# Softmax maxima split by GpSimd instead of VectorE, and P.V of two head groups normalised together, in an attention and mixture-of-experts kernel

## The chip, the cores and the metric

The kernel runs on one core of a Trainium2 chip. The core has TensorE (PE), VectorE (DVE), ScalarE (ACT), GpSimd (POOL) and SyncE (SP), each with its own queue of instructions that it works off in order. They meet through semaphores. What counts is the time of one execution on the device, in microseconds.

## What is computed

The reference is one post-norm layer: causal attention of 16 heads of width 8 over 8 batches of 512 tokens, a layer norm, a mixture of 14 experts of which each token takes two, and another layer norm. The part around the change is this:

```
scores = einsum('bnqd,bnkd->bnqk', Q, K) * scale
scores = where(causal, scores, -inf)
attn   = softmax(scores, axis=-1)
out    = einsum('bnqk,bnkd->bnqd', attn, V)
x      = layernorm(x + out @ Wo.T + bo)
```

## The kernel before, in words

The attention part walks over 8 batches (`b`), and in each over four rounds (`c` = 0 to 3, `NG`). A round serves a group of four heads and has ten steps (`k`, `NBANK`). The four engines that compute each have a loop `body(b, odd)` with these same rounds and steps, written out by hand, so the order of work on every engine is fixed by the tables of steps (`MISC`, `UNIT_AT`, `PV_AT`, `SCATTER_AT`, ...) and nothing is reordered at run time.

For a head group three things go on, spread over four rounds:

- **Maxima, two rounds ahead.** In round `c` TensorE makes masked scores of group `c + 2` (`score_unit`, L985 and L998) into two alternating pairs of PSUM banks. VectorE takes their negated row maxima (`reduce_unit`, L1349) at steps 1, 3, 5, 7 and 9, and after the last one `split_maxima` makes them into two bfloat16 parts, a rounded one and the rest, which a third instruction turns from columns to rows (L1374, L1376, L1382). In the next round, at step 3 (`M_AT`), ScalarE issues two transfers (L853) that put the two parts as rows 6 and 7 into the stacked queries `qst`, so that the maximum is subtracted within the next matmul.
- **Probabilities, in the group's own round.** At each step TensorE makes a bank of transposed scores (`score_bank`, L951), alternating over two banks, and waits for the exponential of two banks earlier. ScalarE takes the exponential of the bank (`exp_bank`, L808). ScalarE's queue is in order: if it waits at step 3 for the maxima of the next group, then its exponential of step 3 of this group stands behind that wait.
- **P.V, one round later.** TensorE multiplies the probabilities with `vst`, the values with a column of ones behind each head's 8, in PSUM bank 6 (`ps_o`, L1037). Two rounds after the group's own, at step 0 (`OT_AT`), VectorE turns that bank, takes the reciprocal of the sums and multiplies (`normalise`, L1358, L1360, L1362), and after the fourth group turns all of it once more (L1368) for the output projection.

GpSimd masks the probabilities (L691, six per round, three behind the exponentials of steps 0 to 4 and three behind those of steps 5 to 9). Between them it has the scatters of the tokens of two batches ago (`send`, L751), two after the second masks of round 0, one after the first and one after the second masks of round 1, two after the first and two after the second of round 2. In the last batch they stand as 2 after the second masks of round 0, then 3 and 3 in round 1. In round 1 it also computes the reciprocal spread of the layer norm (L669 to L675), ahead of the second masks, for which it waits for VectorE's statistics (L1417). At the end of round 2 it writes the tokens' numbers (`place_ids`, L731, L734). After the attention comes the experts' part, on all engines.

## Time and profile before

| | |
|---|---|
| median of 3 runs | 552.31 us (551.79 to 553.13) |
| the profiled execution | 552.37 us, its span 550.6 us |
| PE busy | 433.3 us (79%) |
| DVE busy | 387.1 us (70%) |
| ACT busy | 327.4 us (59%) |
| POOL busy | 277.3 us (50%) |
| chain that ended last | PE 47%, ACT 15%, issue 11%, DVE 8%, POOL 2% |

The profiled execution's time is its span and 1.77 us around it. The busy times are sums over the whole span, in which the attention takes the first two thirds. The chain is followed back from the last instruction to what released each step, and shows which engine's work set the time and where.

### The profile page before, as it was taken

The numbers are of one execution on the slowest core, as the hardware profiler recorded it, in microseconds if no ns is written. First come the engines' busy times: TensorE is split into PE (matmuls) and PEld (weight loads), VectorE is DVE, ScalarE is ACT, GpSimd is POOL, SyncE is SP. The second block draws the span as 40 slices with busy tenths as digits, with TensorE's granted clock in tenths as the row PEclk, the third lists the DMA queues.
The fourth block names the chain that finished last, engine by engine and source line by source line (L and its number), as shares of the span: only waits on it lengthen the run. The fifth ranks groups of instructions, "written<-read, shape, count | busy, mean of one in ns | idle before, by whom it ended". The sixth has DMA issues, their size and how long they took to land.

```text
span 550.6 us, 20536 instructions
## 1 busy us (share of the span) xinstructions
PE 433.3 (79%) x8282; PEld 282.0 (51%) x8282; DVE 387.1 (70%) x1042; ACT 327.4 (59%) x778; POOL 277.3 (50%) x443
## 2 busy tenths in 40 slices
PE   7789998988987998898888877388466867787870
PEld 2355454544544454454454443147465767677870
DVE  6878799988988788988888877347734444452082
ACT  5286767766766756856756646256445666665045
POOL 6022324457357247347347455605656565565364
PEclk9899999999999999999999896789779899887996
DMA  6556686443443444444433210121433322220463
GB/s 183 168 153 183 207 264 186 151 126 108 156 132 99 146 116 121 151 120 123 145 103 117 63 42 23 59 60 50 128 94 104 81 78 69 69 66 29 143 203 114
DMA packets 77501, 65.18 MB, mean 118 GB/s; under 512 B 12102, under 2 KB 71757, under 8 KB 77408
## 3 DMA queue, kind: packets, MB, share of 16 engines
q1 hardware_dynamic: 68240, 55.01, 33.6%
q0 software_dynamic: 4512, 8.54, 4.9%
q8 instruction: 66, 1.08, 0.8%
q10 hardware_dynamic: 4656, 0.34, 0.6%
q14 instruction: 27, 0.22, 0.1%
HBM read 36.88 MB, written 25.46 MB: 113 GB/s over the span
## 4 chain that ended last, share of the span: by engine, by line
PE 47%; ACT 15%; issue 11%; DVE 8%; another core or an unknown queue 8%; DMA 5%; ACTq 3%; POOL 2%; SPq 0%; DVEq 0%; POOLq 0%
PE psum L951 15%; ACT probs L808 10%; PE psum L1037 10%; PE psum L1192 7%; PE psum L1209 6%; PE psum L985 6%; DVE nmax L1349 3%; ACTq L853 3%; DMA experts<-o_dram 3%; PE psum L1184 2%; DMA qst<-nmrows 1%; PE psum L998 1%; ACT xr L940 1%; DVE w_cur L1592 1%
## 5 line engine op out<-in xcount | busy, mean ns | idle before, releaser
L808 ACT ACTIVATE probs<-psum 128x512 f32<-128x512 f32 x320 | 183.0, 597 | 100.1 <-PE psum L951 70.8
L1349 DVE TENSOR_REDUCE nmax<-psum 128x2 f32<-128x1024 f32 (+7 forms) x256 | 181.4, 748 | 35.7 <-PE psum L998 28.7
L691 POOL TENSOR_SCALAR_AFFINE_SELECT probs<-probs 128x512 f32<-128x512 f32 x186 | 85.6, 487 | 140.9 <-ACT probs L808 139.9
L951 PE MATMUL psum<-qst,kst 128*32 128x512 bf16 (+3 forms) x2048 | 130.3, 309 | 30.8 <-ACT probs L808 14.6
L759 POOL DMA_INDIRECT o_dram<-probs,xs x77 | 77.6, 1008 | 65.8 <-DVE probs L1582 43.2
L985 PE MATMUL psum<-kst,qst 128*32 128x448 bf16 (+7 forms) x2048 | 104.1, 290 | 7.4 <-issue 3.0
L951 PEld LDWEIGHTS psum<-qst,kst 128*32 128x32 bf16 x2048 | 46.6, 97 | 90.2 <-ACT probs L808 47.0
L1037 PE MATMUL psum<-probs,vst 128*32 128x512 f32 (+3 forms) x1024 | 89.5, 457 | 0.0
L998 PE MATMUL psum<-bmask,bident 128*32 128x64 bf16 (+2 forms) x1280 | 68.4, 200 | 4.0 <-issue 4.0
L985 PEld LDWEIGHTS psum<-kst,qst 128*32 128x32 bf16 x2048 | 49.3, 98 | 29.4 <-issue 10.9
L998 PEld LDWEIGHTS psum<-bmask,bident 128*32 128x32 bf16 x1280 | 36.2, 98 | 17.7 <-issue 5.4
L1037 PEld LDWEIGHTS psum<-probs,vst 128*32 128x32 f32 x1024 | 31.4, 115 | 18.5 <-issue 15.4
L1192 PE MATMUL psum<-xsT,kst 128*128 128x128 f32 x148 | 25.8, 301 | 15.6 <-issue 12.3
L906 ACT ACTIVATE xsT<-psum 128x128 f32<-128x128 f32 x77 | 22.1, 289 | 26.8 <-PE psum L1184 10.3
L1192 PE MATMUL psum<-xsT,w_cur 128*128 128x128 f32 x160 | 29.7, 317 | 8.6 <-issue 6.0
L914 ACT ACTIVATE hT_sb<-psum,w_cur 128x128 f32<-128x128 f32 x80 | 25.3, 374 | 15.7 <-PE psum L1192 9.5
L1582 DVE TENSOR_TENSOR probs<-psum,w_cur 128x128 f32<-128x128 f32 x40 | 11.5, 287 | 32.6 <-PE psum L1209 16.8
L914 ACT ACTIVATE hT_sb<-psum,kst 128x128 f32<-128x128 f32 x74 | 23.6, 379 | 16.0 <-remote 12.3
L1192 PEld LDWEIGHTS psum<-xsT,w_cur 128*128 128x128 f32 x160 | 25.5, 227 | 10.5 <-issue 10.1
L1192 PEld LDWEIGHTS psum<-xsT,kst 128*128 128x128 f32 x148 | 21.7, 210 | 17.9 <-issue 17.9
L1209 PE MATMUL psum<-w_cur,hT_sb 128*128 128x128 f32 x160 | 26.4, 291 | 2.6 <-issue 1.8
L1582 DVE TENSOR_TENSOR probs<-psum,kst 128x128 f32<-128x128 f32 x37 | 10.6, 287 | 24.8 <-PE psum L1209 14.8
(220 smaller groups left out, 686.8 us busy)
## 6 DMA issues: line engine op xcount, KB each, us to landing
kst<-dk SPq DMA_DIRECT2D x62, 128.0 KB, 3.0
qst<-dq SPq DMA_DIRECT2D x31, 256.0 KB, 3.3
xs<-xs_dram SPq DMA_DIRECT2D x77, 66.0 KB
experts<-o_dram SPq DMA_DIRECT2D x7, 512.0 KB, 4.8
dk<-k SPq DMA_DIRECT2D x7, 384.0 KB, 2.5
dq<-q SPq DMA_DIRECT2D x7, 384.0 KB
xT_sb<-in_xT SPq DMA_DIRECT2D x8, 256.0 KB
xTv_sb<-in_xT SPq DMA_DIRECT2D x8, 256.0 KB, 3.6
```

What stands on the lines that cost most here:

```text
L691: pool.affine_select(out=view, in_=view, compare_op=ALU.is_ge, fill=0.0, base=0, pattern=[[0, view.shape[1]], [1, P]], channel_multiplier= ...
L759: pool.indirect_dma_start(o_dram, bass.IndirectOffsetOnAxis(xs[:, u, D:D + 1].bitcast(I32), 0), y_sb[:, u, :], None, bounds_check=TOPK * N ...
L808: act.activation(probs[:, c % 2, p, kk * T:(kk + 1) * T], ps_t[:, k % 2, :], ACT.Exp, scale=SCALE).then_inc(S["exp_done"], 1)
L906: act.activation(xsT[:, j % RING, :], psum[:, j % 2, 0:P], ACT.Copy).then_inc(S["xsT_copied"], 1)
L914: last = act.activation(hT_sb[:, j % RING, P * ch:P * ch + P], psum[:, 2 + j % 2, P * ch:P * ch + P], ACT.Gelu, bias=expert(j)[:, B1_AT + ...
L951: last = pe.matmul(out[32 * g:32 * g + 32], stationary[:, 32 * g:32 * g + 32], moving, skip_group_check=True, **flags)
L985: pe.matmul(bank[32 * g:32 * g + 32, at:at + w], qst[:, c, e, first:first + STRIP], kst[:, c, h, e, 0:w], start=(at == 0), stop=False, ski ...
L998: last = pe.matmul(diag_blocks[32 * g:32 * g + 32], bident[:, 0:STRIP], bmask[:, 0:len(UNIT_PARTS[u]), 0:masked], start=False, stop=True, ...
L1037: last = pe.matmul(ps_o[32 * g:32 * g + 32, P * j:T], vst[:, j, 4 * c + g, :], probs[:, c % 2, g // 2, at:at + w], start=(j == 0), stop=(j ...
L1192: last = pe.matmul(psum[:, 2 + first % 2, P * ch:P * ch + P], expert(first)[:, P * ch:P * ch + P], xsT[:, first % RING, :], start=True, st ...
L1209: last = pe.matmul(y_bank(second), hT_sb[:, second % RING, P * ch:P * ch + P], expert(second)[:, W2_AT + P * ch:W2_AT + P * ch + D], start ...
L1349: last = dve.tensor_reduce(nmax[:, c, 2 * t:2 * t + 2], ps[:, :, at:at + TWO * (t + 1)], AX.X, ALU.max, negate=True)
```

## The change

The two small VectorE instructions that split the maxima are dropped. VectorE turns the maxima as they are, in float32 with zero columns between them, into a new tile `nmt`, and GpSimd makes the rounded part and the rest out of that, at the head of each of its rounds. ScalarE's transfers wait for the second of these (`m_split`) in place of VectorE's turn (`m_turned`). The tile `vst` has 16 columns of zeros ahead of each head's values, so that P.V of an even group fills rows 0 to 8 of each 32 and that of an odd group adds into rows 16 to 24 of the same bank. `normalise` then runs once for two groups, only in odd rounds.

```diff
-        vst = sb("vst", [P, NQ, H, 32])
-        nmax = sb("nmax", [P, NG, 16])
-
-        nmq = sb("nmq", [P, 2, 32], BF16)
-        nmrows = sb("nmrows", [P, 2, 32], BF16)
+        vst = sb("vst", [P, NQ, H, 48])
+        nmax = sb("nmax", [P, NG, 16, 2])
+
+        nmt = sb("nmt", [P, 2, 32])
+        nmrows = sb("nmrows", [P, 2, 2, 32], BF16)
...
-        rz = sb("rz", [P, TB])
+        rz = sb("rz", [P, TB, 2])
...
+                    if live(ahead(b, c, 1)[0]):
+                        split_maxima(*ahead(b, c, 1))
...
+            def split_maxima(b, c):
+
+                n = b * NG + c
+                pool.wait_ge(S["m_turned"], n + 1)
+                if not (n < 2):
+
+                    pool.wait_ge(S["m_rows"], 32 * (n - 1))
+                rows = nmrows[:, c % 2]
+                pool.tensor_copy(rows[:, 0, :], nmt[:, c % 2, :]).then_inc(S["m_split"], 1)
+                pool.wait_ge(S["m_split"], 2 * n + 1)
+                pool.tensor_tensor(rows[:, 1, :], nmt[:, c % 2, :], rows[:, 0, :], ALU.subtract
+                                   ).then_inc(S["m_split"], 1)
...
-                act.activation(vst[:, first:first + 2, :, 0:HD],
+                act.activation(vst[:, first:first + 2, :, 16:16 + HD],
...
-                            act.wait_ge(S["m_turned"], n + 1)
+                            act.wait_ge(S["m_split"], 2 * (n + 1))
                             for part_of in range(2):
                                 act.dma_start(qst[6 + part_of:P:64, oc, :, :].rearrange("h e (s r) -> h e s r", r=STRIP),
-                                              nmrows[part_of:P:2, oc % 2, :]).then_inc(S["m_rows"], 16)
+                                              nmrows[0:P:2, oc % 2, part_of, :]).then_inc(S["m_rows"], 16)
...
-                    if n >= 1:
-                        pe.wait_ge(drained["ot"], n)
+                    if c % 2 == 0 and n >= 2:
+                        pe.wait_ge(drained["ot"], n // 2)
...
-                        last = pe.matmul(ps_o[32 * g:32 * g + 32, P * j:T], vst[:, j, 4 * c + g, :],
-                                         probs[:, c % 2, g // 2, at:at + w], start=(j == 0), stop=(j == 2),
-                                         skip_group_check=True)
+                        own = 16 - 16 * (c % 2)
+                        last = pe.matmul(ps_o[32 * g:32 * g + 32, P * j:T], vst[:, j, 4 * c + g, own:own + 32],
+                                         probs[:, c % 2, g // 2, at:at + w], start=(j == 0 and c % 2 == 0),
+                                         stop=(j == 2 and c % 2 == 1), skip_group_check=True)
...
+            dve.memset(nmax[:], 0.0)
...
-            dve.memset(vst[:, :, :, HD + 1:32], 0.0).then_inc(S["const_ready"], 1)
-            dve.memset(vst[:, :, :, HD:HD + 1], 1.0).then_inc(S["const_ready"], 1)
+            dve.memset(vst[:, :, :, 0:16], 0.0)
+            dve.memset(vst[:, :, :, 16 + HD + 1:48], 0.0).then_inc(S["const_ready"], 1)
+            dve.memset(vst[:, :, :, 16 + HD:16 + HD + 1], 1.0).then_inc(S["const_ready"], 1)
...
-                n = b * NG + c
-                dve.wait_ge(S["pv_filled"], n + 1)
-                if not (n < 1):
-                    dve.wait_ge(S["o_ready"], n)
+                pairs = (b * NG + c) // 2
+                dve.wait_ge(S["pv_filled"], b * NG + c + 1)
+                if not (pairs < 1):
+                    dve.wait_ge(S["o_ready"], pairs)
                 dve.transpose(ov[:].rearrange("p n w -> p (n w)"), ps_o).then_inc(drained["ot"], 1)
-                dve.wait_ge(drained["ot"], n + 1)
-                dve.reciprocal(rz[:].unsqueeze(2), ov[:, :, HD:HD + 1]).then_inc(S["rz_ready"], 1)
-                dve.wait_ge(S["rz_ready"], n + 1)
-                dve.tensor_tensor(o_sb[:, :, HD * c:HD * c + HD], ov[:, :, 0:HD],
-                                  rz[:].unsqueeze(2).to_broadcast([P, TB, HD]), ALU.mult).then_inc(S["o_ready"], 1)
+                dve.wait_ge(drained["ot"], pairs + 1)
+                halves = ov[:].rearrange("p n (two w) -> p n two w", two=2)
+                dve.reciprocal(rz[:].unsqueeze(3), halves[:, :, :, HD:HD + 1]).then_inc(S["rz_ready"], 1)
+                dve.wait_ge(S["rz_ready"], pairs + 1)
+                first = HD * (c - 1)
+                dve.tensor_tensor(o_sb[:, :, first:first + 2 * HD].rearrange("p n (two d) -> p n two d", two=2),
+                                  halves[:, :, :, 0:HD], rz[:].unsqueeze(3).to_broadcast([P, TB, 2, HD]), ALU.mult
+                                  ).then_inc(S["o_ready"], 1)
                 if c == NG - 1:
                     if not (b == 0):
                         dve.wait_ge(filled["wob"], b)
-                    dve.wait_ge(S["o_ready"], n + 1)
+                    dve.wait_ge(S["o_ready"], pairs + 1)
                     dve.transpose(onT_sb[:], o_sb[:].rearrange("p n w -> p (n w)")).then_inc(drained["on"], 1)
...
-            def split_maxima(b, c):
+            def turn_maxima(b, c):
                 n = b * NG + c
                 dve.wait_ge(S["s_reduced"], NUNIT * (n + 1))
-                split = nmq[:, c % 2, :].rearrange("p (s two) -> p two s", two=2)
-                dve.tensor_copy(split[:, 0, :], nmax[:, c, :]).then_inc(S["m_high"], 1)
-                dve.wait_ge(S["m_high"], n + 1)
-                dve.tensor_tensor(split[:, 1, :], nmax[:, c, :], split[:, 0, :], ALU.subtract
-                                  ).then_inc(S["m_split"], 1)
-                dve.wait_ge(S["m_split"], n + 1)
                 if not (n < 2):
 
-                    dve.wait_ge(S["m_rows"], 32 * (n - 1))
-                dve.transpose(nmrows[:, c % 2, :], nmq[:, c % 2, :]).then_inc(S["m_turned"], 1)
+                    dve.wait_ge(S["m_split"], 2 * (n - 1))
+                dve.transpose(nmt[:, c % 2, :], nmax[:, c, :, :].rearrange("p s two -> p (s two)")
+                              ).then_inc(S["m_turned"], 1)
...
-                                split_maxima(sb_, sc_)
-                        if k == OT_AT and live(ahead(b, c, -2)[0]):
+                                turn_maxima(sb_, sc_)
+                        if k == OT_AT and live(ahead(b, c, -2)[0]) and c % 2 == 1:
```

How the instructions move is seen at two places on GpSimd and one on VectorE. The first is GpSimd in round 1 of batch 2 and the start of round 2, from the spread of the layer norm on, before:

```order
L669 TENSOR_SCALAR vpe<-mv 128x4
L670 TENSOR_SCALAR moff<-mv 128x4
L672 TENSOR_TENSOR rstd<-vpe,mhalf 128x4
L675 TENSOR_TENSOR moff<-moff,rstd 128x4
L691 AFFINE_SELECT probs<-probs 128x4x128
L691 AFFINE_SELECT probs<-probs 128x2x128 x2
L751 DMA xs_dram<-x_even_first,pos 59264x132
L691 AFFINE_SELECT probs<-probs 128x4x128
L691 AFFINE_SELECT probs<-probs 128x2x128 x2
L751 DMA xs_dram<-x_even_second,pos 59264x132 x2
```

and now:

```order
L669 TENSOR_SCALAR vpe<-mv 128x4
L670 TENSOR_SCALAR moff<-mv 128x4
L672 TENSOR_TENSOR rstd<-vpe,mhalf 128x4
L675 TENSOR_TENSOR moff<-moff,rstd 128x4
L693 AFFINE_SELECT probs<-probs 128x4x128
L693 AFFINE_SELECT probs<-probs 128x2x128 x2
L766 DMA xs_dram<-x_even_first,pos 59264x132
L723 CAST nmrows<-nmt 128x32
L725 TENSOR_TENSOR nmrows<-nmt,nmrows 128x32
L693 AFFINE_SELECT probs<-probs 128x4x128
L693 AFFINE_SELECT probs<-probs 128x2x128 x2
L766 DMA xs_dram<-x_even_second,pos 59264x132 x2
```

The split of the maxima (the two rows that write `nmrows`) stands behind the spread, the three masks and the scatter, and ahead of the masks of round 2. The second place is GpSimd at the end of round 2 of batch 2, before:

```order
L691 AFFINE_SELECT probs<-probs 128x4x128
L691 AFFINE_SELECT probs<-probs 128x2x128 x2
L751 DMA xs_dram<-x_even_second,pos 59264x132 x2
L731 CAST x_odd_first<-slot 128x4
L731 CAST x_odd_second<-slot 128x4
L734 TENSOR_SCALAR slot<-slot 128x8
L691 AFFINE_SELECT probs<-probs 128x4x128
L691 AFFINE_SELECT probs<-probs 128x2x128 x2
```

and now:

```order
L693 AFFINE_SELECT probs<-probs 128x4x128
L693 AFFINE_SELECT probs<-probs 128x2x128 x2
L766 DMA xs_dram<-x_even_second,pos 59264x132 x2
L746 CAST x_odd_first<-slot 128x4
L746 CAST x_odd_second<-slot 128x4
L749 TENSOR_SCALAR slot<-slot 128x8
L723 CAST nmrows<-nmt 128x32
L725 TENSOR_TENSOR nmrows<-nmt,nmrows 128x32
L693 AFFINE_SELECT probs<-probs 128x4x128
L693 AFFINE_SELECT probs<-probs 128x2x128 x2
```

Here the split stands behind the three masks, two scatters and the three instructions that write the tokens' numbers. The third place is VectorE at the end of round 1 of batch 2 and the start of round 2, before:

```order
L1417 BN_AGGR mv<-st 128x2 x4
L1445 TENSOR_TENSOR y_lg<-y_lg,bo_lg 128x56
L1349 TENSOR_REDUCE nmax<-psum 128x2
L1374 CAST nmq<-nmax 128x16
L1376 TENSOR_TENSOR nmq<-nmax,nmq 128x16
L1382 STREAM_TRANSPOSE nmrows<-nmq 128x32
L1358 STREAM_TRANSPOSE ov<-psum 128x512
L1360 RECIPROCAL rz<-ov 128x16
L1362 TENSOR_TENSOR o_sb<-ov,rz 128x16x8
```

and now:

```order
L1433 BN_AGGR mv<-st 128x2 x4
L1461 TENSOR_TENSOR y_lg<-y_lg,bo_lg 128x56
L1367 TENSOR_REDUCE nmax<-psum 128x2
L1397 STREAM_TRANSPOSE nmt<-nmax 128x32
L1367 TENSOR_REDUCE nmax<-psum 128x2
```

Of the three instructions of the split one is left, and the normalisation, which stood at the head of round 2, is gone from it; at the head of rounds 1 and 3 it still stands, for two groups. The order on ScalarE is as before: its two transfers stand between the exponentials of steps 2 and 3, with `m_split` as what the first waits for.

## Rows read from the trace of the kernel before

**Rows 1.** Busy time of each engine, one batch in the middle.

```profile
126.00:167.50 41.50, 36.20 (x920) 20.32 (x916) 36.65 (x92) 28.09 (x56) 22.44 (x40) 1.00 0.43 131
```

**Rows 2.** Waits over the whole span: total, times, longest.

```profile
ACT probs L808 <- PE psum L951: 70.8, 96, 2.7
PEld psum L951 <- ACT probs L808: 47.0, 102, 2.5
...
PEld psum L985 <- DVE nmax L1349: 5.1, 11, 0.9
```

**Rows 3.** Chain of waits, round 2 of batch 4: start, length, what.

```profile
207.62 0.52 ACTq L853
...
208.18 0.61 ACT probs L808
...
208.83 0.40 PE psum L951 x4
```

**Rows 4.** Groups by shape: VectorE's normalisation and its split of the maxima.

```profile
L1358 DVE STREAM_TRANSPOSE ov<-psum 128x512 f32<-128x512 f32 x32 | 22.0, 686 | 2.4 <-PE psum L1037 2.0 <-issue 0.4
...
L1362 DVE TENSOR_TENSOR o_sb<-ov,rz 128x128 f32<-128x128 f32 x32 | 9.9, 309 | 1.1
...
L1374 DVE CAST nmq<-nmax 128x16 bf16<-128x16 f32 x32 | 8.4, 263 | 1.1
L1360 DVE RECIPROCAL rz<-ov 128x16 f32<-128x16 f32 x32 | 8.1, 253 | 1.1
...
L1376 DVE TENSOR_TENSOR nmq<-nmax,nmq 128x16 bf16<-128x16 f32 x32 | 7.6, 237 | 1.1
```

**Rows 5.** Timeline of GpSimd, rounds 1 and 2 of batch 4.

```profile
196.53 0.98 POOL L751 DMA_INDIRECT xs_dram<-x_even_first,pos  x1 [0.30 <-issue]
...
205.54 0.22 POOL L669 TENSOR_SCALAR vpe<-mv 128x4 f32<-128x4 f32 x1 [2.96 <-DVE mv L1417]
...
207.15 0.20 POOL L675 TENSOR_TENSOR moff<-moff,rstd 128x4 f32<-128x4 f32 x1
207.30 1.40 POOL L691 TENSOR_SCALAR_AFFINE_SELECT probs<-probs 128x512 f32<-128x512 f32 x3
208.88 1.11 POOL L751 DMA_INDIRECT xs_dram<-x_even_first,pos  x1 [0.17 <-issue]
```

**Rows 6.** Timeline of ScalarE's queue, rounds 1, 2 and 3 of batch 4.

```profile
198.29 0.53 ACTq L853 DMA_DIRECT2D qst<-nmrows  x1
...
207.07 1.07 ACTq L853 DMA_DIRECT2D qst<-nmrows  x2
...
219.19 1.06 ACTq L853 DMA_DIRECT2D qst<-nmrows  x2
```

**Rows 7.** Timeline of GpSimd ahead of round 3 of batch 4.

```profile
216.31 0.41 POOL L691 TENSOR_SCALAR_AFFINE_SELECT probs<-probs 128x256 f32<-128x256 f32 x1 [0.25 <-ACT probs L808]
...
219.75 0.30 POOL L734 TENSOR_SCALAR slot<-slot 128x8 f32<-128x8 f32 x1
```

**Rows 8.** Timeline of VectorE, last reduction but one of round 1, batch 4.

```profile
203.48 1.29 DVE L1349 TENSOR_REDUCE nmax<-psum 128x2 f32<-128x640 f32 x2 [0.34 <-PE psum L998]
```

**Rows 9.** Timeline, round 2 of batch 1: the transfer, then GpSimd.

```profile
82.85 1.06 ACTq L853 DMA_DIRECT2D qst<-nmrows  x2
...
83.20 2.78 POOL L691 TENSOR_SCALAR_AFFINE_SELECT probs<-probs 128x512 f32<-128x512 f32 x6
```

**Rows 10.** Timeline, round 2 of batch 7: the transfer, then GpSimd.

```profile
336.24 1.06 ACTq L853 DMA_DIRECT2D qst<-nmrows  x2
...
339.00 0.97 POOL L751 DMA_INDIRECT xs_dram<-x_odd_second,pos  x1 [0.30 <-issue]
```

**Rows 11.** Chain of waits: batch 0, batch 5 and the end of batch 7.

```profile
43.78 0.61 DVE ov L1358
...
249.51 1.22 DVE nmax L1349
...
349.88 5.30 issue
```

More of the change, by code:

```diff
@@ L221, in post_ln_attention_moe @@
             st_zeroed xT_loaded xTv_loaded x_loaded xbo_ready
-            q_parts k_parts q_left k_left q_stored k_stored m_high m_split m_turned
+            q_parts k_parts q_left k_left q_stored k_stored m_split m_turned
             m_rows st_filled exp_done s_filled s_reduced masked
@@ L1202, in step @@
                     elif second == FULL + 2:
-                        pe.wait_ge(drained["ot"], NG * B)
+                        pe.wait_ge(drained["ot"], NG * B // 2)
                     elif second == FULL + 3:
@@ L1348, in reduce_unit @@
                 for t, at in UNIT_PARTS[u]:
-                    last = dve.tensor_reduce(nmax[:, c, 2 * t:2 * t + 2], ps[:, :, at:at + TWO * (t + 1)], AX.X,
+                    last = dve.tensor_reduce(nmax[:, c, 2 * t:2 * t + 2, 0], ps[:, :, at:at + TWO * (t + 1)], AX.X,
                                              ALU.max, negate=True)
```

## The prediction

> **What bounds the kernel now.** I first read the busy times of one batch in the middle of the attention. In 41.5 us TensorE is busy for 36.2 and VectorE for 36.65 [rows 1], which looks as if relief for VectorE must pay. So the second view is the list of waits. ScalarE waits for TensorE's scores for 70.8 us in all, TensorE's weight loads wait for ScalarE's exponentials for 47.0, but for VectorE's reductions only 5.1 [rows 2]. The two score banks tie TensorE and ScalarE into one loop, and VectorE, though as busy, mostly keeps up beside it. The third view is the chain of waits. In round 2 of batch 4 it runs from the exponential of step 2 through ScalarE's own issue of the maxima's transfer (0.52 us at 207.62) into the exponential of step 3 (208.18) and from there to TensorE's next bank (208.83) [rows 3]. The same link of some 0.5 us on ScalarE's queue stands in the chain in nearly every round. That is the reader's point: ScalarE's queue at step 3 has no slack, and what makes it wait there for one microsecond makes the kernel one microsecond longer.
>
> **What the change removes.** Per group VectorE loses a cast (263 ns) and a subtraction (237 ns); per pair of groups it had two normalisations of 686 + 253 + 309 = 1,248 ns [rows 4]. The joint one keeps the transposition of 128x512 (686). Its reciprocal has 32 elements in place of 16 and its product 256 in place of 128, which the trace does not show; the reciprocal is bounded by the 253 of now and the 309 of the product of 128, and I take 270; the product lies between 309 (128 elements) and 686 (512), in proportion 430. So a pair costs 1.39 us in place of 2.50, and with the two splits VectorE loses 1.11 + 1.00 = 2.1 us per pair, 34 us over 16 pairs. Hardly any of it is on the chain. It is where the chain runs over VectorE: in batch 0, where it passes through the normalisation at the head of round 2 (43.78) [rows 11] with the split before it. There cast, subtraction and normalisation go, 0.61 + 0.253 + 0.309 + 0.263 + 0.237 = 1.7 us. TensorE's matmuls keep their count and shapes, since P.V still has 32 columns, half of them zeros as before. The added fills of `nmax` and `vst` at the start lie on VectorE ahead of its first work on TensorE's results; I cost them at nothing, and at 1 us if that cover is gone.
>
> **What the change adds.** GpSimd gets a copy and a subtraction of 128x32 per group, with a wait between them. The trace has no GpSimd instruction of that size. Its small ones take 0.20 to 0.22 us for 128x4 [rows 5] and 0.30 for 128x8, a mask of 128x256 takes 0.41 [rows 7]. So one takes 0.2 to 0.41, and the pair with some 0.1 us of semaphore between 0.5 and 0.9 us; I take 0.65, nearer to the small ones.
>
> The Trainium skill (GPSIMD Engine Reference, Engine selection) says that elementwise work with two inputs belongs on VectorE, since GpSimd is about twice as slow. By that the pair would take 2 x 0.5 = 1.0 us, and the sum below would be 12 x 0.35 = 4 us higher. The rows above speak for less at this size, but that rule does point against this change.
>
> **Where the wait falls.** The size of the pair is the smaller part. It stands in GpSimd's queue at the head of a round, behind all that GpSimd still has of the round before, and ScalarE stands behind it at step 3. So for each round I set the end of GpSimd's last work plus 0.65 against the start of ScalarE's transfer.
>
> - Round 2, batch 4. GpSimd waits for the layer norm's statistics until 205.54, computes the spread until 207.35, masks for 1.40 us and scatters from 208.88 to 209.99 [rows 5]. With the split it is 210.64. ScalarE issued at 207.07 [rows 6]. Late by **3.57 us**. It is not the load of VectorE that sets 205.54: the reductions ahead of those statistics began when TensorE had filled the banks (0.34 us idle at 203.48) [rows 8], so a lighter VectorE does not bring it forward.
> - Round 3, batch 4. The last mask of round 2 is at 216.31, behind it come two scatters and the numbers of the tokens until 220.05 [rows 7]; with the split 220.70. ScalarE issued at 219.19 [rows 6]. Late by **1.51 us**. All this is released by ScalarE's own exponentials, so it stays as late when round 2 has shifted everything.
> - Round 1, batch 4: the scatter ends at 197.51 [rows 5], the split at 198.16, and ScalarE issued at 198.29 [rows 6]. In time, by 0.13 us. Round 0 has only masks before it and is in time by some tenths too.
>
> Batches 2 to 6 repeat this, five of them: 5 x 5.08 = 25.4 us. Batch 1 has no scatters, but the spread: six masks start at 83.20 and take 2.78, half of them come before the split, which ends at 83.20 + 1.39 + 0.65 = 85.24 against 82.85 [rows 9]: 2.4 us. Batch 7 has three scatters in round 1, the last from 339.00 to 339.97, so 340.62 against 336.24 [rows 10]: 4.4 us, and no later split. Batch 0 has none of it.
>
> The sum of the twelve stalls is 25.4 + 2.4 + 4.4 = 32.2. From it I take what is covered: 0.9 in batch 1, and 1.0 in batch 5, where the chain at this place runs over a reduction of VectorE that ends at 250.73 [rows 11], later after the transfer than in batch 4; 1.7 for batch 0, as above; and 1.0 at the end, since TensorE stands idle in batch 7 for 5.30 us at 349.88 with nothing that releases it [rows 11], some of which may not shift. I add 0.3 for the first group, whose split is on the way to the first exponential. 32.2 - 0.9 - 1.0 - 1.7 - 1.0 + 0.3 = 27.9 us. On the profiled execution's 552.37 that is **580 us**; its time is within 0.1 of the median of the runs, 552.31.
>
> What is queued behind the waiting instructions: on ScalarE the exponentials from step 3 on, for which TensorE waits two banks later and GpSimd's masks too; on GpSimd behind the split, the first masks of the round, which P.V needs only in the next round, so 0.65 us there is free. The transfer itself lands within the seven steps to the next round, as before, since those steps shift with it.
>
> **Rivals.**
>
> 1. *Only VectorE's relief counts, faster.* If GpSimd's work ended before ScalarE's step 3, nothing would be late, and the change would gain up to the 1.7 us of batch 0 and what TensorE waits for VectorE, 5.1 us: 552.4 - 5 = 547. For it speaks that VectorE is 88% busy. It decides at 3.57 us: so much earlier the spread in round 1 would have to end. The 0.34 us of idle time ahead of it says that it cannot, and round 3 would have to come 1.5 us earlier too.
> 2. *The stalls are partly absorbed, 560 to 568.* If after each stall of ScalarE something catches up, such as waits of ScalarE for TensorE (70.8 us in all), about half is left, 552.4 + 14 = 566. Against it: those waits of ScalarE are for scores that TensorE makes only after an earlier exponential, so they shift along. TensorE has no queue of its own to work off in the stall.
> 3. *More rounds are late, above 588.* The margins of rounds 0 and 1 are 0.1 to 0.4 us. With the pair at 0.9 us, twelve stalls grow by 0.25 each (3 us), and some 13 rounds are late by about 0.2 (3 us); with 1 us of uncovered fills and without the deductions of 1.9 and 1.0, 552.4 + 27.9 + 3 + 3 + 1 + 2.9 = 590.
>
> The Trainium skill (SBUF — State Buffer, SBUF: two separate sides) has a further mechanism: an instruction of VectorE with two inputs in SBUF and one of GpSimd block each other for their whole length. In this kernel that would make the subtraction wait for a small VectorE instruction, by at most the 0.31 us of such a product, and lies within rival 3; no row of before shows this pair.
>
> **How the numbers follow.** The forecast, 568 to 588, has 0.80; rival 1 with its neighbours down to no change 0.05; rival 2 0.09; rival 3 0.06. The range of 568 to 588 comes from the bounds: upwards 3 + 3 us for a longer pair and 2 of the deductions, downwards 12 us if each of twelve stalls finds 1 us of cover. A difference within 0.2% (1.1 us) is what a measurement of this kernel cannot tell from no change. Faster 0.04, same 0.02, slower 0.94.
>
> **What would show it.** In the profile of after, ScalarE's first transfer of round 2 starts right behind GpSimd's subtraction, some 3.5 us after the exponential of step 2 began, and in round 3 some 1.5 us; GpSimd and its spread and scatters enter the chain in rounds 2 and 3 with a batch period of 46 to 47 us in place of 41.5; batch 0 is 1 to 2 us shorter; the two instructions take 0.2 to 0.4 us each. VectorE is about 34 us less busy, and idle for longer. The prediction is wrong if those transfers start without a wait, if the exponentials behind the stall come closer together and give it back, or if the statistics for the spread come microseconds earlier.

## The result and the profile after

| | before | after |
|---|---|---|
| median of all runs | 548.76 us (544.8 to 553.13, 10 runs) | 581.47 us (579.67 to 584.48, 10 runs) |
| ratio, after to before | | 1.0602, 95% interval 1.0557 to 1.0646 |
| the profiled execution | 552.37 us, span 550.6 | 582.57 us, span 580.8 |

The change makes the kernel 6.0% slower, some 33 us by the medians and 30.2 us between the two profiled executions. The forecast was 580 us. It stood on 552.37 us for the kernel before, so the loss that it named was 27.9 us; against the median of all ten runs, 548.76, the measured loss is 32.7 us, and part of what makes 580 so near is that its base was high.

First the page of after: the span, the busy times (share of the span, instructions) and the engines' shares of the chain of waits.

```profile
span 580.8 us, 20504 instructions
## 1 busy us (share of the span) xinstructions
PE 434.0 (75%) x8282; PEld 281.1 (48%) x8282; DVE 357.7 (62%) x932; ACT 327.6 (56%) x778; POOL 291.9 (50%) x507
...
PE 41%; issue 13%; ACT 11%; POOL 10%; another core or an unknown queue 7%; DVE 6%; DMA 5%; ACTq 4%; SPq 2%; DVEq 0%; POOLq 0%
```

VectorE is 29.4 us less busy than before (34 foreseen), and the kernel is 30 us longer. TensorE and ScalarE are as busy as they were. GpSimd, which had 2% of the chain of waits, has 10%. Next is GpSimd's timeline in rounds 1 to 3 of batch 4, which answers to [rows 5] and [rows 7] (start, length, instruction, idle time before it).

```profile
220.21 0.22 POOL L669 TENSOR_SCALAR vpe<-mv 128x4 f32<-128x4 f32 x1 [2.93 <-DVE mv L1433]
...
223.51 1.10 POOL L766 DMA_INDIRECT xs_dram<-x_even_first,pos  x1 [0.17 <-issue]
224.63 0.22 POOL L723 CAST nmrows<-nmt 128x32 bf16<-128x32 f32 x1
224.94 0.25 POOL L725 TENSOR_TENSOR nmrows<-nmt,nmrows 128x32 bf16<-128x32 f32 x1
...
237.23 0.26 POOL L749 TENSOR_SCALAR slot<-slot 128x8 f32<-128x8 f32 x1
237.55 0.21 POOL L723 CAST nmrows<-nmt 128x32 bf16<-128x32 f32 x1
237.85 0.25 POOL L725 TENSOR_TENSOR nmrows<-nmt,nmrows 128x32 bf16<-128x32 f32 x1
```

And ScalarE's, of the same stretch, which answers to [rows 6].

```profile
225.21 1.06 ACTq L868 DMA_DIRECT2D qst<-nmrows  x2
226.32 1.08 ACT L823 ACTIVATE probs<-psum 128x512 f32<-128x512 f32 x2 [3.97 <-issue]
...
238.13 1.06 ACTq L868 DMA_DIRECT2D qst<-nmrows  x2
```

The subtraction ends at 225.19 and ScalarE's transfer starts at 225.21; in round 3 it is 238.10 and 238.13. In both rounds the transfer leaves the instant that GpSimd has the second part, behind spread, masks and scatter in the one round and behind scatters and token numbers in the other. The exponential of step 3 came 3.97 us after the one before it had ended. The chain of waits says the same (start, length, what); it answers to [rows 3].

```profile
224.94 0.26 POOL nmrows L725
...
225.21 0.52 ACTq L868
...
225.76 0.52 ACTq L868
...
226.32 0.61 ACT probs L823
...
226.97 0.62 PE psum L966 x4
```

Before, this link was 0.5 us long, behind an exponential. Now it is GpSimd's subtraction, both issues of ScalarE, the exponential and then TensorE's next bank. That VectorE is not the cause is seen in its own timeline ahead of the statistics, the answer to [rows 8].

```profile
218.15 1.29 DVE L1367 TENSOR_REDUCE nmax<-psum 128x2 f32<-128x640 f32 x2 [0.34 <-PE psum L1013]
...
219.75 0.36 DVE L1433 BATCH_NORM_AGGREGATE mv<-st 128x2 f32<-128x6 f32 x4
```

The idle 0.34 us ahead of the reduction is what it was, to the digit: the statistics come when TensorE's banks come.

The starts of the transfers measure what each round lasts. The table takes them from ScalarE's timeline, as means over batches 2 to 6, from the start of the transfer of one round to that of the next, in us. The kernels other than before and after are those of the next section.

| kernel | 0 to 1 | 1 to 2 | 2 to 3 | 3 to 0 | batch |
|---|---|---|---|---|---|
| before | 11.60 | 8.76 | 12.11 | 9.63 | 42.11 |
| after | 11.63 | 12.24 | 12.94 | 10.53 | 47.34 |
| wait_only | 11.58 | 11.85 | 12.58 | 9.36 | 45.36 |
| longer_pair | 11.68 | 12.51 | 13.29 | 10.81 | 48.29 |
| maxima_only | 11.56 | 12.29 | 12.82 | 10.28 | 46.94 |
| split_before_scatters | 11.91 | 10.94 | 9.76 | 10.20 | 42.81 |
| spread_last | 11.93 | 8.82 | 9.48 | 9.95 | 40.18 |
| maxima_spread_last | 12.04 | 8.85 | 9.59 | 10.10 | 40.58 |
| pv_only | 11.61 | 8.73 | 11.48 | 9.28 | 41.10 |
| before_spread_last | 11.64 | 8.77 | 12.19 | 9.63 | 42.22 |
| pv_spread_last | 11.65 | 8.76 | 12.18 | 9.63 | 42.21 |

Two things have to be kept in mind with this table. The traces come from different chips, and chips differ: the kernel before has a median of 540.9 us beside the first four experiments, of 549.5 and 546.7 beside the later ones, and its only trace is one of 550.6 us. So what a kernel gains or loses is read from the ratios, and the table says in which round. And TensorE does not stand at the same place at each of these starts: from the transfer of round 2 to that of round 3 of batch 4 it loads weights 232 times in the kernel before, 208 times in after and in spread_last, and 168 times in split_before_scatters, so a part of what one round loses the others gain. The last column is free of that, since a batch has the same loads in all of them, but for a few records.

### The profile page after: what moved, and what is told of

Read it like the earlier page. It is cut to its first block, busy times and chain, and to the rows that moved or that the text cites. A ratio compares the mean times of both kernels' runs of the same rounds, so it can differ in the third digit from the quotient of the medians.

```text
span 580.8 us, 20504 instructions
## 1 busy us (share of the span) xinstructions
PE 434.0 (75%) x8282; PEld 281.1 (48%) x8282; DVE 357.7 (62%) x932; ACT 327.6 (56%) x778; POOL 291.9 (50%) x507
## 4 chain that ended last, share of the span: by engine, by line
PE 41%; issue 13%; ACT 11%; POOL 10%; another core or an unknown queue 7%; DVE 6%; DMA 5%; ACTq 4%; SPq 2%; DVEq 0%; POOLq 0%
PE psum L966 11%; PE psum L1053 10%; ACT probs L823 7%; PE psum L1208 6%; PE psum L1000 6%; PE psum L1225 5%; ACTq L868 4%; DVE nmax L1367 3%; POOL xs_dram L766 3%; POOL probs L693 3%; DMA experts<-o_dram 2%; PE psum L1200 1%; PE psum L1013 1%; ACT xr L955 1%
## 5 line engine op out<-in xcount | busy, mean ns | idle before, releaser
L1367 DVE TENSOR_REDUCE nmax<-psum 128x2 f32<-128x1024 f32 (+7 forms) x256 | 182.0, 751 | 94.4 <-PE psum L1013 84.2
L966 PE MATMUL psum<-qst,kst 128*32 128x512 bf16 (+3 forms) x2048 | 131.8, 316 | 55.9 <-ACT probs L823 46.0
L1000 PE MATMUL psum<-kst,qst 128*32 128x448 bf16 (+7 forms) x2048 | 106.2, 299 | 5.7 <-DVE nmax L1367 2.4
L1000 PEld LDWEIGHTS psum<-kst,qst 128*32 128x32 bf16 x2048 | 50.8, 101 | 26.5 <-issue 9.6
L1013 PEld LDWEIGHTS psum<-bmask,bident 128*32 128x32 bf16 x1280 | 37.8, 101 | 16.9 <-issue 4.9
L1208 PE MATMUL psum<-xsT,w_cur 128*128 128x128 f32 x160 | 27.1, 295 | 14.2 <-ACT hT_sb L929 8.2
L1053 PEld LDWEIGHTS psum<-probs,vst 128*32 128x32 f32 x1024 | 29.1, 116 | 17.6 <-issue 15.0
L1208 PEld LDWEIGHTS psum<-xsT,w_cur 128*128 128x128 f32 x160 | 22.7, 205 | 16.3 <-issue 16.3
L1225 PE MATMUL psum<-kst,hT_sb 128*128 128x128 f32 x148 | 24.3, 289 | 4.3 <-issue 2.5
```

The source lines that it names most:

```text
L966: last = pe.matmul(out[32 * g:32 * g + 32], stationary[:, 32 * g:32 * g + 32], moving, skip_group_check=True, **flags)
L1000: pe.matmul(bank[32 * g:32 * g + 32, at:at + w], qst[:, c, e, first:first + STRIP], kst[:, c, h, e, 0:w], start=(at == 0), stop=False, ski ...
L1013: last = pe.matmul(diag_blocks[32 * g:32 * g + 32], bident[:, 0:STRIP], bmask[:, 0:len(UNIT_PARTS[u]), 0:masked], start=False, stop=True, ...
L1053: last = pe.matmul(ps_o[32 * g:32 * g + 32, P * j:T], vst[:, j, 4 * c + g, own:own + 32], probs[:, c % 2, g // 2, at:at + w], start=(j == ...
L1208: last = pe.matmul(psum[:, 2 + first % 2, P * ch:P * ch + P], expert(first)[:, P * ch:P * ch + P], xsT[:, first % RING, :], start=True, st ...
L1225: last = pe.matmul(y_bank(second), hT_sb[:, second % RING, P * ch:P * ch + P], expert(second)[:, W2_AT + P * ch:W2_AT + P * ch + D], start ...
```

## The experiments

Theory A is that of the prediction: the place of the split in GpSimd's queue makes ScalarE wait at step 3. Rival B is that the joint bank of P.V costs. Rival C is that the two instructions are dear on GpSimd wherever they stand. Ratios are to the kernel before, run beside each on the same chip.

**pv_only.** The diff's hunks on `vst`, `rz`, `pv` and `normalise` alone, and the maxima as before:

```diff
+                    if c % 2 == 0 and n >= 2:
+                        pe.wait_ge(drained["ot"], n // 2)
...
+                        if k == OT_AT and live(ahead(b, c, -2)[0]) and c % 2 == 1:
...
                                 split_maxima(sb_, sc_)
```

> Only the P.V half: two head groups in one bank, one normalisation for both; the maxima are split by VectorE as before. Theory A (the loss is ScalarE's wait at step 3 for the split in GpSimd's queue): nothing of the loss is left, ratio to the kernel before 0.992 to 1.003, VectorE some 18 us less busy. Rival B (the joint bank costs, since P.V of an odd group adds to an even one and the bank comes free half as often): slower by 10 us or more.

Measured 0.9944 (0.9912 to 0.9975), 538.43 us against 540.89. B falls: this half costs nothing and gains about half a per cent, for some 16 us less of VectorE (371.1 us busy).

**maxima_only.** The other half alone; P.V and its normalisation are as before.

```diff
+                            act.wait_ge(S["m_split"], 2 * (n + 1))
...
                         if k == OT_AT and live(ahead(b, c, -2)[0]):
```

> Only the maxima half: VectorE turns float32 maxima, GpSimd splits them at the head of each round; P.V and its normalisation as before. Theory A: the whole loss, ratio 1.055 to 1.070. Rival B: near 1.0 to 1.03.

Measured 1.0708 (1.0641 to 1.0775), 579.92 us against 540.89. The whole loss is in this half. The ratio lies just above the range expected (1.055 to 1.070), its interval reaches into it.

**split_before_scatters.** On GpSimd the split stands behind the second masks of a round, ahead of its scatters:

```diff
-                    if live(ahead(b, c, 1)[0]):
-                        split_maxima(*ahead(b, c, 1))
...
+                            if p == 1 and live(ahead(b, c, 2)[0]):
+                                split_maxima(*ahead(b, c, 2))
                             send_rows(b, c, p, odd)
```

> The changed kernel with the split moved ahead of the scatters that follow the second masks of a round, and of the writing of the tokens' numbers; behind the spread and the second masks as before. Theory A: the wait of round 3 goes (1.5 us) and that of round 2 falls by one scatter of 1.3 us in batches 2 to 6, by three in batch 7, 18 us less than the changed kernel, ratio to before 1.02 to 1.035. Rival C (the two instructions themselves are dear on GpSimd, or block each other with VectorE, and their place does not matter): as the changed kernel, 1.055 to 1.065.

Measured 1.0188 (1.0126 to 1.0249), 553.23 us against 540.89. That is a hair under the range expected (1.02 to 1.035), with an interval that spans its end. Two thirds of the loss go with the same instructions in another place, so C falls. The remainder is where it should be. GpSimd in round 1 of batch 4 of this kernel:

```profile
213.83 0.20 POOL L727 CAST nmrows<-nmt 128x32 bf16<-128x32 f32 x1
214.12 0.24 POOL L729 TENSOR_TENSOR nmrows<-nmt,nmrows 128x32 bf16<-128x32 f32 x1
214.86 1.12 POOL L770 DMA_INDIRECT xs_dram<-x_even_first,pos  x1 [0.49 <-issue]
```

And ScalarE:

```profile
214.40 1.06 ACTq L872 DMA_DIRECT2D qst<-nmrows  x2
215.51 0.60 ACT L827 ACTIVATE probs<-psum 128x512 f32<-128x512 f32 x1 [2.62 <-issue]
```

The transfer starts 0.04 us behind the subtraction, which still stands behind the spread and its masks, and the exponential waited 2.62 us. The gain over the changed kernel is 4 points where A expected 2.5 to 4. Rounds 2 to 3 fell from 12.94 to 9.76 us, though only 1.5 us of GpSimd's lateness was foreseen there; a part is the moved border of the round (168 loads in place of 208), and more on the rest under rival 1.

**spread_last.** In addition the spread of the layer norm stands behind split and second masks:

```diff
-                            if c == 1 and p == 1 and live(b - 1):
-                                reciprocal_spread(b - 1)
...
                                 split_maxima(*ahead(b, c, 2))
+                            if c == 1 and p == 1 and live(b - 1):
+                                reciprocal_spread(b - 1)
                             send_rows(b, c, p, odd)
```

> As split_before_scatters, and in round 1 the spread of the layer norm (four instructions, 1.8 us, and their wait for the statistics) stands behind the second masks and the split. Theory A: no transfer is late by more than some 0.5 us, ratio to before 0.995 to 1.008. Rival C: as the changed kernel, 1.055 to 1.065. Should the layer norm's rows on ScalarE now wait for the spread (1.8 us later than before, with about 1.5 us of room), 1.01 to 1.02.

Measured 0.9861 (0.9793 to 0.9928), 535.77 us against 540.89. It is faster than the kernel before, which A had not expected. GpSimd at the end of round 1 of batch 4 of this kernel:

```profile
202.04 0.21 POOL L727 CAST nmrows<-nmt 128x32 bf16<-128x32 f32 x1 [0.65 <-DVE nmt L1401]
202.34 0.24 POOL L729 TENSOR_TENSOR nmrows<-nmt,nmrows 128x32 bf16<-128x32 f32 x1
202.66 0.22 POOL L669 TENSOR_SCALAR vpe<-mv 128x4 f32<-128x4 f32 x1
```

And ScalarE:

```profile
202.70 1.06 ACTq L872 DMA_DIRECT2D qst<-nmrows  x2
...
207.79 1.07 ACT L827 ACTIVATE probs<-psum 128x512 f32<-128x512 f32 x2
```

The subtraction ends at 202.58, the transfer starts at 202.70. GpSimd waited 0.65 us for VectorE's turn, no longer the other way round. The ratio lies 0.9 points under the low end of A's range (0.995), and before_spread_last, pv_spread_last, spread_last_again and maxima_spread_last take that up.

**wait_only.** This one separates the wait from the work. It is the kernel before, with VectorE doing all it did, and one fill on GpSimd at the head of a round, for which ScalarE's transfer waits too. It fills one column, of a tile of two that the rounds use in turn:

```diff
+                    if live(ahead(b, c, 1)[0]):
+                        pool.memset(late_mark[:, c % 2:c % 2 + 1], 0.0).then_inc(S["m_late"], 1)
...
                             act.wait_ge(S["m_turned"], n + 1)
+                            act.wait_ge(S["m_late"], n + 1)
```

> The kernel before, with its maxima split by VectorE and its normalisation as they were, and one thing added: GpSimd sets two columns of an unused tile at the head of each round (a fill of 0.1 us), and ScalarE's transfer of the maxima waits for that fill too. Theory A (the place in GpSimd's queue is what costs, not the arithmetic put there): nearly the whole loss, twelve waits shorter by 0.45 us each than with the split, ratio to before 1.045 to 1.065. Rival C (the two instructions on GpSimd cost by themselves): 1.0 to 1.01.

Measured 1.0474 (1.0423 to 1.0525), 574.27 us against 549.54. GpSimd at the head of round 2 of batch 3:

```profile
172.15 1.10 POOL L754 DMA_INDIRECT xs_dram<-x_odd_first,pos  x1 [0.18 <-issue]
173.27 0.11 POOL L681 MEMSET late_mark<- 128x1 f32 x1
```

And ScalarE:

```profile
173.47 1.06 ACTq L857 DMA_DIRECT2D qst<-nmrows  x2
174.57 1.70 ACT L811 ACTIVATE probs<-psum 128x512 f32<-128x512 f32 x3 [3.69 <-issue]
```

A fill of 0.11 us a round, 3.5 us of work in all, costs 26 us (the 4.7% of the ratio on the 549.54 beside it; the two medians lie 24.7 apart). The exponential waited 3.69 us, 0.3 less than in the changed kernel, as a fill is shorter than a split. This is the strongest evidence for A: nothing is moved to GpSimd here but a place to wait.

**longer_pair.** The changed kernel with two more copies ahead of the split:

```diff
+                for n2 in range(2):
+                    pool.tensor_copy(spare[:, n2, :], nmt[:, c % 2, :])
                 pool.tensor_copy(rows[:, 0, :], nmt[:, c % 2, :]).then_inc(S["m_split"], 1)
```

> The changed kernel with two more copies of the same size (into an unused tile) ahead of the split on GpSimd, some 0.45 us per group. Theory A: they lengthen the twelve late rounds by 0.45 us each and make some rounds 0 and 1 late, 5 to 9 us over the changed kernel, ratio to before 1.070 to 1.085. If ScalarE's wait had cover, no change.

Measured 1.0716 (1.0656 to 1.0777), 588.45 us against 549.54, at the lower end. Of a batch it makes 48.29 us in place of 47.34. That is 0.95 us more, two late rounds at 0.48 each, about two copies' length (the two traces are from different runs, and one round of longer_pair has the lower clock longer, so this is no finer than some tenths). The price of the pair does go onto the chain, but once per late round.

**before_spread_last.** The kernel before with the spread moved as above.

```diff
+                            if c == 1 and p == 1 and live(b - 1):
+                                reciprocal_spread(b - 1)
                             send_rows(b, c, p, odd)
```

> The kernel before with only the spread of the layer norm moved behind the second masks of round 1. spread_last came out 1.4% faster than before. If the moved spread is what gained that (the second masks of round 1 no longer wait for the statistics): ratio 0.985 to 0.993. If it was VectorE's relief: 0.997 to 1.003.

Measured 1.0030 (0.9996 to 1.0065). The moved spread gains nothing by itself.

**pv_spread_last.** The P.V half and the moved spread, the maxima split by VectorE.

```diff
+                        if k == OT_AT and live(ahead(b, c, -2)[0]) and c % 2 == 1:
...
                                 split_maxima(sb_, sc_)
```

> The P.V half and the moved spread, maxima split by VectorE as before: no wait for GpSimd is left on ScalarE's transfer. If the gain of spread_last needs VectorE free of the split: 0.99 to 0.995. If moved spread and P.V half add up: 0.980 to 0.987, as fast as spread_last or faster.

Measured 0.9934 (0.9898 to 0.9970), the same as the P.V half alone. So neither of these, nor both, make the gain of spread_last.

**spread_last_again** and **maxima_spread_last**, together on one chip. The second is spread_last without the P.V half:

```diff
                                 split_maxima(*ahead(b, c, 2))
...
                         if k == OT_AT and live(ahead(b, c, -2)[0]):
```

> spread_last once more, on another chip or at another time, since it came out faster than the kernel before: 0.980 to 0.992 if that holds, 0.995 to 1.003 if it was chance.

> spread_last without the P.V half: GpSimd splits the maxima ahead of spread and scatters, VectorE normalises each group alone. The P.V half alone gave 0.994 and the moved spread alone 1.003. If the split taken off VectorE gains by itself once it is not late: 0.988 to 0.996. If it gains nothing: 0.998 to 1.006, and the gain of spread_last needs both halves.

Measured 0.9894 (0.9839 to 0.9949) for spread_last_again and 0.9839 (0.9796 to 0.9882) for maxima_spread_last, 540.14 and 537.66 us against 546.71. The gain holds, and it belongs to the maxima half: taken off VectorE and put where GpSimd is in time, the split saves 1.6%, more than expected. The P.V half adds nothing to that; the two intervals overlap, so whether it costs a little there stays open. The version with the maxima half, split ahead of spread and scatters, beats both kernels.

## Why the prediction was right, point by point

**The bound.** "ScalarE's queue at step 3 has no slack" held. Per batch of 2 to 6 the forecast was 3.57 + 1.51 = 5.08 us, and the table has 47.34 - 42.11 = 5.23. Of the rounds, 1 to 2 grew by 3.48 (3.57 foreseen). That place of the prediction, its mechanism and its size, is confirmed; that the sum for the batch comes out to 0.15 us is luck, as the round after it shows below.

**The instructions.** Those that the trace before did not show are here by shape (busy time and mean ns, idle time before).

```profile
L725 POOL TENSOR_TENSOR nmrows<-nmt,nmrows 128x32 bf16<-128x32 f32 x32 | 7.9, 246 | 2.7
...
L723 POOL CAST nmrows<-nmt 128x32 bf16<-128x32 f32 x32 | 7.1, 222 | 16.6 <-DVE nmt L1397 16.1
...
L1382 DVE TENSOR_TENSOR o_sb<-ov,rz 128x256 f32<-128x256 f32 x16 | 6.8, 425 | 0.6
...
L1379 DVE RECIPROCAL rz<-ov 128x32 f32<-128x32 f32 x16 | 5.6, 353 | 0.5
```

The copy took 222 ns and the subtraction 246, within the 0.2 to 0.41 taken; with their gap the pair is 0.56 us where 0.65 was taken. The twofold time that the Trainium skill (GPSIMD Engine Reference, Engine selection) gives for elementwise work with two inputs on GpSimd does not show in the subtraction, to which alone of the two it applies: VectorE took 237 ns for that of 128x16, and 263 for the cast [rows 4]. Nor is the subtraction ever held up in itself, as rival 3 had it for small instructions of VectorE beside it: all 32 take 245 to 248 ns. The product of 256 took 425 (430 taken), the reciprocal 353, above the bound of 309 that I had set. Both of these are VectorE's, whose reductions mostly wait for TensorE now.

**Round 3 and the clock.** Rounds 2 to 3 grew by 0.83 us, not 1.51, and rounds 3 to 0 by 0.90, where nothing was foreseen. The first I cannot derive; the kernel before has a slack in that round which I had missed. ScalarE stands still there for 2.1 to 2.2 us in each of batches 2 to 6, while in after no wait of that round behind the late transfer is over 1.6 us. In the kernel before:

```profile
214.40 0.60 ACT L808 ACTIVATE probs<-psum 128x512 f32<-128x512 f32 x1 [2.19 <-remote]
```

The second is a cost that I had not priced, that of TensorE's clock. First the stretches of after around the stall of round 2 (busy times of PE, PEld, DVE, ACT, POOL, then the granted clock, DMA share, GB/s):

```profile
214.00:220.00 6.00, 5.48 (x155) 3.31 (x148) 5.49 (x18) 3.97 (x7) 2.37 (x4) 1.00 0.18 53
220.00:226.50 6.50, 2.83 (x80) 1.32 (x72) 3.99 (x11) 1.86 (x4) 4.54 (x10) 1.00 0.45 134
226.50:232.00 5.50, 4.73 (x80) 2.17 (x80) 1.99 (x5) 3.48 (x8) 3.35 (x5) 0.69 0.09 26
```

And before, behind the transfer of the same round:

```profile
207.00:213.00 6.00, 5.02 (x144) 2.83 (x142) 5.52 (x13) 4.17 (x9) 5.25 (x11) 1.00 0.34 101
```

In the stretch from 220 to 226.5 TensorE is busy for 2.83 us of 6.50. In the one after it the granted clock is 0.69, so part of it is at the lower of the two levels, 1.2 GHz. In the chain the four matmuls of a bank take 0.62 us there, where before they took 0.40 [rows 3].

What that costs is seen in rounds 3 to 0, since the kernel before has them at either clock. Its batches 3 and 4:

```profile
175.70:186.56 10.86, 9.55 (x212) 4.96 (x215) 7.90 (x22) 7.28 (x14) 3.52 (x10) 0.84 0.40 129
219.19:228.36 9.17, 7.84 (x211) 4.41 (x215) 8.09 (x22) 7.16 (x14) 3.53 (x10) 1.00 0.50 156
```

And those of after:

```profile
190.16:200.98 10.82, 8.73 (x200) 4.43 (x196) 5.72 (x15) 6.68 (x13) 3.17 (x8) 0.84 0.29 92
238.13:248.85 10.72, 8.71 (x200) 4.52 (x204) 6.76 (x18) 6.68 (x13) 3.17 (x8) 0.84 0.31 98
```

Before, batches 2, 4 and 5 take 9.17 or 9.18 us with a granted clock of 1.00, and batch 3 takes 10.86 with 0.84. After, all five have a granted clock of 0.82 to 0.84. Where the kernel before had the lower clock too, in batches 3 and 6, this round did not grow (10.86 and 9.77 us before, 10.82 and 9.70 after); in the other three it grew by 1.4 to 1.7 us. That is the 0.90. Rounds 2 to 3 of after have a granted clock of 0.87 in every batch, so their 0.83 holds some of this cost as well. An error upwards and one downwards nearly cancel in a batch, and that is luck.

**The deductions.** These were the weak terms, and here the prediction failed in parts. Batch 0, from its first transfer to that of batch 1, was to be 1.7 us shorter and is 0.6 longer (36.36 against 35.79). The step that failed is that the chain "is where it runs over VectorE: in batch 0". It left VectorE there, as foreseen, but another one was next. The chain of waits after, in batch 0:

```profile
28.29 0.80 SPq L446
...
35.45 4.82 DMA dq<-q
...
40.29 4.73 DMA qst<-dq
...
45.06 0.40 PE psum L1000 x4
```

From 28.29 on SyncE's queue issues the loads of `Wo` and `bv`, then the store of q, which takes 4.82 us to land, and its reload, 4.73, and TensorE's score unit starts at 45.06 when the load is there. I had asked what is late next for ScalarE but not for this relief. The late reload is not all of it, and is not in every trace: in maxima_only, pv_only and spread_last the chain runs over TensorE without a break from some 38.4 us to the reduction of VectorE at 44.64 to 44.89, which started at 44.99 before, and batch 0 lasts 35.40 to 35.45. So even there the relief was worth under 0.4 us and not 1.7, because TensorE's own work is nearly as long. Batch 1 grew by 3.6 us (41.78 against 38.18), not by 2.4 - 0.9. Why is not shown. Its granted clock is 0.96 where it was 1.00 before; the cover by VectorE's reduction that I took off may have gone with VectorE's load; and this batch lasts anything from 37.59 to 39.31 us in the kernels with no late round. In batch 7 the last stretch between transfers, rounds 0 to 2, grew by 3.6 against 4.4, and behind the last transfer after is 4.0 us shorter (210.4 against 214.4) where I had taken 1.0. Start, batches and end together: 0.3 + 0.6 + 3.6 + 26.2 + 3.6 - 4.0 = 30.3, from the unrounded times 30.2 us (27.9 foreseen).

**Rival 1.** It asked for a spread that ends 3.6 us earlier and priced that case at 547, 0.990 of before. The chip did not do it by itself, but moving the split did, and gave 0.9861 and 0.9894. The price came out, but not for the reason given: of its two terms the 1.7 us of batch 0 are under 0.4, as above. What I had written next to it, that "hardly any" of VectorE's relief is on the chain, was too little: the maxima half in time gives 0.984, 9 us, and all the waits of TensorE's weight loads for VectorE before are 5.1 [rows 2]. The table shows where the rest may lie: rounds 2 to 3 last 12.1 us in the kernel before, 12.19 and 12.18 in the two with a moved spread and VectorE's split, and 9.5 to 9.8 in those that split early on GpSimd (rounds 0 to 1 and 3 to 0 give back 0.3 to 0.6 each, and a batch as a whole is 1.5 to 1.9 shorter with the spread moved as well). In that round TensorE's weight loads of the kernel before stand still again and again without a releaser:

```profile
213.62 0.10 PEld L998 LDWEIGHTS psum<-bmask,bident 128*32 128x32 bf16 x2 [0.62 <-issue]
...
214.35 0.81 PEld L1037 LDWEIGHTS psum<-probs,vst 128*32 128x32 f32 x16 [0.54 <-issue]
...
219.14 0.15 PEld L985 LDWEIGHTS psum<-kst,qst 128*32 128x32 bf16 x4 [0.52 <-issue]
```

In maxima_spread_last the same stretch of its batch 4, from 204.50 to 214.10, has this:

```profile
211.43 0.38 PEld L1056 LDWEIGHTS psum<-probs,vst 128*32 128x32 f32 x12 [0.20 <-issue]
212.43 0.15 PEld L970 LDWEIGHTS psum<-qst,kst 128*32 128x32 bf16 x7 [0.47 <-issue]
```

I counted, in rounds 2 to 3 of batches 2 to 6, the weight loads with an "issue" of 0.45 to 0.75 us ahead of them. Their mean sum per round is 1.71 us in the kernel before (three each time), 2.17 in before_spread_last, 2.49 in pv_spread_last and 1.25 in pv_only (whose round is 0.63 us shorter than before), but 0.00 in spread_last, 0.37 in its second run and 0.19 in maxima_spread_last. They do not explain the round by themselves: split_before_scatters has 0.98 of them in a round of 9.76 us, and pv_spread_last has 0.8 more than the kernel before in a round that is no longer. Over whole batches, where no border moves, the two go together better (means of batches 2 to 6):

| kernel | such stops, us a batch | batch, us | granted clock |
|---|---|---|---|
| before | 3.93 | 42.11 | 0.98 |
| before_spread_last | 4.02 | 42.22 | 0.98 |
| pv_spread_last | 4.50 | 42.21 | 0.98 |
| pv_only | 2.89 | 41.10 | 0.99 |
| spread_last_again | 2.09 | 40.42 | 1.00 |
| maxima_spread_last | 1.65 | 40.58 | 1.00 |
| spread_last | 1.54 | 40.18 | 1.00 |

So the batches with the early split and the moved spread are 1.5 to 1.9 us shorter than before, have 1.8 to 2.4 us fewer of these stops, and none of them has a round at the lower clock. These parts can't be added up, since they overlap, and since TensorE's matmuls can run on during a stop of its weight loads, as they do at 214.35. Nor do all these traces come from one chip. The one pair from one chip of which one splits early on GpSimd and the other on VectorE, spread_last and pv_only, differs by 1.35 us of stops and 0.92 us of batch. Shown by ratios on the same chip is that the early split with the moved spread gains 1.1 to 1.6% and that the moved spread alone gains nothing. What stops TensorE there was not tried and stays open. A lead that the traces give: of the 33 stops in batches 2 to 6 of the kernel before, 25 touch one of GpSimd's scatters, which fill 19% of that time; the 0.62 us ahead of 213.62 lie within the one from 212.82 to 213.79. As both recur at fixed places of a batch, that can be coincidence.

**Rivals 2 and 3.** No absorption to speak of (5.23 of 5.08 per batch). Rounds 0 and 1 stayed in time: 0 to 1 lasts 11.63 against 11.60. What was idle instead is VectorE, as two lines of the waits of after show (total, times, longest):

```profile
DVE nmax L1367 <- PE psum L1013: 84.2, 81, 4.2
...
ACT probs L823 <- issue: 32.8, 16, 7.1
```

The reductions waited 28.7 us for TensorE before and 84.2 now; the 32.8 us of "issue" on ScalarE are mostly the late transfers, at most 7.1 at once, in the last batch with its three scatters.

## What to carry to other kernels

Work moved to an idle engine is priced first by where it stands in that engine's queue, and only then by its length: here 0.11 us of fill in the wrong place cost 26 us, and two more copies behind the same wait about 0.5 us per late round. Set the end of what is ahead of it against the start of its reader, round by round, and if it is late, move it ahead of work that nobody waits for; the same two instructions went from +7.1% (maxima_only) to -1.6% (maxima_spread_last) that way. And where a relief shortens a stretch of the chain, look for the second longest path through that stretch before counting it.

## What the runs showed of the hardware

- A stall of TensorE can cost more than its length. After 4.04 us in which it did nothing the granted clock was 0.69 over the next 5.5 us, where before it was 1.00. What a drop of the clock costs shows in one round of the kernel before: 10.86 us with a granted clock of 0.84, 9.17 with 1.00.
- GpSimd is no slower than VectorE on instructions this small: 222 and 246 ns for 128x32 against 263 and 237 for 128x16.
- TensorE's weight loads stop for 0.5 to 0.6 us at a time with no releaser in the profile, 3.9 us a batch before and 1.5 to 2.1 with the split early on GpSimd and the spread moved, without one instruction more or less on TensorE. The batches differ by 1.5 to 1.9 us; how much of that the stops make, and what makes the stops, is not shown.
- A round that is measured by the events of one engine can hold different amounts of another's work: 232, 208 or 168 weight loads of TensorE between the same two transfers of ScalarE.
